# Pixel norms as fp32 products with a column of ones, and the high half copied from the normalised chunk

### Which function is being tuned?

```python
x = x + L0(gn(x), negative_dict)          # x: 16 x 512 x 64 x 64, fp32; gn: 32 groups
x = x + L1(gn(x), w_dw, w_pw, bn1, bn2)   # sign -> depthwise 3x3 -> bn -> sign -> 1x1 -> bn

def L0(x, negative_dict):                 # 512 dictionary rows of 512 channels
    f_norm = x / norm(x, axis=1)          # one norm for each pixel, over the channels
    d_norm = negative_dict / norm(negative_dict, axis=1)
    sim = einsum('bchw,nc->bnhw', f_norm, d_norm)
    dist = (1.0 - sim) * 0.5
    apm, index = min(dist, axis=1), argmin(dist, axis=1)
    replace_map = apm < 0.625
    return where(replace_map, negative_dict[index], x)
```

### Which lines change?

GpSimd sets up one more tile, a column of ones. `norms` multiplies each 128 x 128 piece of the sum of squares, as fp32 weights, by that column, so that four columns of `misc` hold the sums over the channels; `take_norm` copies the four. ScalarE's `high` reads `g_ring` and waits for its own earlier write of it, in place of normalising `X` again, and is issued after `mids` and `g_again`, just ahead of `square`.

```diff
+        ones = sb("ones", [P, 1], FP32)
...
+            pool.memset(ones[:], 1.0).then_inc(pool_setup, 1)
...
-            act.wait_ge(pool_setup, 4)
+            act.wait_ge(pool_setup, 5)
...
             def high(g, k):

                 at_least(act, sim_ok, NT * (g - 1))
-                a.activation(g_hi[:, g % 2, k], X[:, slot(g), k, block_px(g)], ACT.Identity,
-                             bias=aff_g[:, slot(g), 1, k:k + 1],
-                             scale=aff_g[:, slot(g), 0, k:k + 1]).then_inc(hi_ok, 1)
+                act.wait_ge(g_ok, KC * g + k + 1)
+                a.activation(g_hi[:, g % 2, k], g_ring[:, k % 2], ACT.Copy).then_inc(hi_ok, 1)
...
                 if g + 1 < BLOCKS:
                     norm_chunk(g + 1, t)
-                    high(g + 1, t)
                 for q, i in UNITS.get(step - 2, []):
                     mids(q, i, 1)
                     mids(q, i, 0)
                 if returned(step + 1):
                     g_again(*returned(step + 1))
                 if g + 1 < BLOCKS:
+                    high(g + 1, t)
                     square(g + 1, t)
...
             def take_norm(g):
                 dve.wait_ge(norm_ok, g + 1)
-                v.reduce_sum(n2[:, g % 2], misc[:].rearrange("p (t c) -> p t c", t=NT), AX.X).then_inc(norm_used, 1)
+                v.tensor_copy(n2[:, g % 2], misc[:, 0:NT]).then_inc(norm_used, 1)
...
-            pe.wait_ge(pool_setup, 4)
+            pe.wait_ge(pool_setup, 5)
...
                 for t in range(NT):
-                    last = t_.transpose(misc[:, t * P:(t + 1) * P], sq_sum[:, g % 2, t * P:(t + 1) * P],
-                                        ident[:])
+                    last = t_.matmul(misc[:, t:t + 1], sq_sum[:, g % 2, t * P:(t + 1) * P], ones[:],
+                                     start=True, stop=True)
                 last.then_inc(norm_ok, 1)
```

### Where does the old version spend its time?

The page is one execution under the profiler, slowest core; times in us unless marked ns, Lnnn a source line. Parts: engine busy times, 40 slices in busy tenths (PEclk is TensorE's granted clock), DMA queues, the critical chain, the costliest instruction groups (busy, mean ns, idle before and its releaser), DMA issues.

```text
span 2744.2 us, 44488 instructions
## 1 busy us (share of the span) xinstructions
PE 2662.0 (97%) x13936; PEld 1383.1 (50%) x13936; DVE 2357.2 (86%) x5319; ACT 2192.9 (80%) x3270; POOL 2189.1 (80%) x2189
## 2 busy tenths in 40 slices
PE   3989999999999999999999999999999999999998
PEld 1444555555555555555555555555555555555543
DVE  6998888888888888889888888888888888877775
ACT  5788887887888888887888888788788788888865
POOL 2888878888888888878888888887888888888864
PEclk9999999999999999999999999999999999999999
DMA  8344565656656556655655655565665665644433
GB/s 299 97 134 136 196 205 201 209 183 223 206 188 224 200 188 215 211 196 198 208 201 201 225 189 202 202 211 187 219 213 180 213 214 188 217 152 146 139 115 139
DMA packets 244668, 526.21 MB, mean 192 GB/s; under 512 B 22209, under 2 KB 22209, under 8 KB 244418
## 3 DMA queue, kind: packets, MB, share of 16 engines
q1 hardware_dynamic: 201792, 389.07, 39.6%
q0 software_dynamic: 40960, 134.25, 16.2%
q10 hardware_dynamic: 1682, 0.04, 0.0%
HBM read 389.06 MB, written 135.27 MB: 191 GB/s over the span
## 4 chain that ended last, share of the span: by engine, by line
PE 85%; DVE 7%; DMA 2%; issue 2%; POOL 2%; ACT 2%; SPq 0%; ACTq 0%; DVEq 0%; POOLq 0%
PE dwp L938 17%; PE pwp L955 15%; PE sim L894 14%; PE sim L896 14%; PE sim L895 14%; PE back L918 7%; DMA x_next<-in_x 2%; PE dwp L945 2%; PE misc L880 2%; DVE bn L649 2%; PE misc L907 1%; DVE back L744 1%; DVE X L752 1%; POOL rows L427 1%; DVE X L768 1%
## 5 line engine op out<-in xcount | busy, mean ns | idle before, releaser
L894 PE MATMUL sim<-dT_hi,g_hi 128*128 128x512 f16 x2048 | 777.1, 379 | 13.8 <-POOL g_lo L394 8.6
L896 PE MATMUL sim<-dT_hi,g_lo 128*128 128x512 f16 x2048 | 777.3, 380 | 0.0
L895 PE MATMUL sim<-dT_lo,g_hi 128*128 128x512 f16 x2048 | 777.2, 380 | 0.0
L517 ACT ACTIVATE sq_ring<-X,aff_q 128x512 f32<-128x512 f32 x512 | 412.1, 805 | 448.8 <-POOL sq_sum L387 448.8
L427 POOL DMA_INDIRECT rows<-table,row_at x512 | 493.1, 963 | 286.8 <-DVE row_at L736 160.0
L394 POOL TENSOR_TENSOR g_lo<-g_ring,g_hi 128x512 f16<-128x512 f32 x512 | 594.2, 1161 | 152.3 <-ACT g_hi L510 148.8
L938 PE MATMUL dwp<-plane,diag 128*128 128x512 bf16 x2304 | 545.7, 381 | 5.8 <-POOL plane L417 5.6
L717 DVE MAX8 tops<-sim 128x8 f32<-128x512 f32 x512 | 356.2, 696 | 218.7 <-PE sim L896 217.5
L955 PE MATMUL pwp<-mid,pw 128*128 128x512 fp8e4 x2048 | 483.7, 379 | 0.1
L524 ACT ACTIVATE g_sel<-X,aff 128x512 f32<-128x512 f32 x512 | 411.2, 803 | 6.5 <-DVE back L744 6.5
L503 ACT ACTIVATE g_ring<-X,aff_g 128x512 f32<-128x512 f32 x512 | 411.7, 804 | 2.9 <-DVE aff_q L708 1.6
(11 more groups left out here) (93 smaller groups left out, 3104.3 us busy)
## 6 DMA issues: line engine op xcount, KB each, us to landing
x_next<-in_x SPq DMA_DIRECT2D x448, 256.0 KB, 5.7
X<-in_x SPq DMA_DIRECT2D x96, 1024.0 KB, 6.7
out<-X SPq DMA_DIRECT2D x96, 1024.0 KB, 6.0
X<-in_x SPq DMA_DIRECT2D x64, 512.0 KB, 5.7
out<-X SPq DMA_DIRECT2D x64, 512.0 KB, 3.6
rows<-table,row_at POOLq DMA_INDIRECT x512, 5.7
rows<-in_L_conv_negative_dict SPq DMA_DIRECT2D x1, 1024.0 KB, 6.1
X<-in_L_conv_w_pw SPq DMA_DIRECT2D x1, 1024.0 KB, 8.6
```

What stands on the lines that cost most here:

```text
L517: a.activation(sq_ring[:, k % 2], X[:, slot(g), k, block_px(g)], ACT.Square, bias=aff_q[:, slot(g), 1, k:k + 1], scale=aff_q[:, slot(g), 0 ...
L894: t_.matmul(sim[t % 2][:], g_h, dT_hi[:, k], start=(k == 0), stop=False)
L895: t_.matmul(sim[t % 2][:], g_h, dT_lo[:, k], start=False, stop=False)
L896: last = t_.matmul(sim[t % 2][:], g_l, dT_hi[:, k], start=False, stop=(k == KC - 1))
```

### What were the times without the change?

| | |
|---|---|
| median of 3 runs | 2746.49 us |
| profiled execution, its own time | 2746.04 us |
| its span | 2744.2 us, granted TensorE clock 0.999 |
| busy: TensorE / VectorE / ScalarE / GpSimd | 2662.0 / 2357.2 / 2192.9 / 2189.1 us (97 / 86 / 80 / 80%) |
| chain that ended last, by engine | PE 85%, DVE 7%, DMA, issue, POOL and ACT 2% each |
| norm transposes on TensorE (L880) | 512, weight load 141 ns, matmul 273 ns median |
| norm reduction on VectorE (L712) | 128, 692 ns median |
| high half on ScalarE (L510) | 512, mean 801 ns |
| ScalarE's wait for the sum of squares | 448.8 us in 128 waits |

### What happened to the run time?

Run time went up by 1.3%.

The kernel after takes 2782.47 us (median of 4 runs, 2782.09 to 2783.11) against 2746.69 us before (4 runs): ratio 1.0132, 95% interval 1.0119 to 1.0145. It is 36 us slower. The profiled execution has a span of 2780.7 us against 2744.2, both at a granted clock of 0.999.

The account below looks back on a forecast made before the run. TensorE, busy 97% of the span, was taken to bound the kernel. From 2746 us, +45 for the norm products, -12 for VectorE's shorter read and 0 for ScalarE's copy gave about 2779 us, range 2742 to 2808.

Parts of the forecast that it names:

- TensorE sets the time and pays for additions almost in full: Where the norms are taken, TensorE is busy 97% of the span, so anything added to its stream is paid almost in full.
- Four products cost 0.78 us, +45 us: TensorE's norms: four fp32 products take 0.78 us where transposes took 0.43; 0.35 us more, times 128 blocks, +45 us.
- The bounds, 0.56 and 0.98 us: Least and most time for a block's four norm products on TensorE, giving +17 and +70 us over the kernel.
- the upper one: Most for four norm products on TensorE: 0.14 us plus six loads of 0.14, 0.98 us, giving +70 us.
- The lower bound: Least for four norm products on TensorE: 4 x 0.14 = 0.56 us, giving +17 us.
- VectorE's shorter read gives back about 12 us of the 70 it saves: VectorE's norm read: a 692 ns reduction becomes a copy near 143 ns, saving 70 us; TensorE's shorter waits count -12 us.
- The copied high half is worth 0: ScalarE's copy of the high half costs what the activation did and comes some 2 us later; ScalarE has slack, counted 0.
- The other side: TensorE's norm products: fp32 loads overlap, 0.10 us a product, VectorE gives back 15 us: 2731 us; chance of faster 0.20.

### Why was the prediction right?

The prediction was 2779 us (2742 to 2808) and the kernel takes 2782.47 us. The main cause of the measured loss: TensorE's four norm products take 0.81 us a block where four transposes took 0.43 us, 49 us over 128 blocks, because each fp32 product is two 128 x 128 weight loads of 0.111 us each that a matmul with one column does not hide. Where a load was hidden, at the first of a block's eight passes (one load and one matmul each), the pass took 0.03 us. With the same products on bf16 weights, one load each, the stretch was 0.10 us and the kernel took 2713.1 us; with each fp32 product issued twice it took 2891.9 us.

**TensorE sets the time and pays for additions almost in full.** Right. It was 97% busy; eight further passes a block, 115 us by the trace, cost 109.4 us.

**Four products cost 0.78 us, +45 us.** Right in mechanism, 0.03 us low in size; +49 us by the trace. The bounds, 0.56 and 0.98 us, were read from one fp32 group-mean product with four columns. The count behind the upper one was right: a first product of 0.14 us, its first load hidden behind the matmul ahead, and six more loads in the open. Only the price of those six was too high, 0.14 us for a measured 0.111 us. The lower bound let every product hide its first load, where only the first product of the four does; the others take 0.22 us. That 0.78 us fell so close to 0.81 is in part luck, since no reason was given for that point between the bounds. The Trainium skill, TensorE: Matmul & The Clock Gate, section "LDWEIGHTS (loading the stationary operand)", puts a load at its columns divided by 1.2 in ns, by which 128 columns would take an estimated 107 ns; the 111 ns of an fp32 pass are close to it. The bf16 pass of 25 ns is not, and the section "Weight-path perf modes — Fast Weight Load (FWL) and DoubleRow" of that page gives a possible reason: the faster load is on for 128 weights of any type but fp32. No run here shows that mode by itself.

**VectorE's shorter read gives back about 12 us of the 70 it saves.** The sum is right (48.6 less 36.5) and so is the place, the reason only half. The place is the product that spreads the mask of kept pixels, which has to wait until VectorE has read the norms out of the same bank: from one TensorE start to the next it was held up by 11.5 us in all before the change and by 0.2 us after it. But with the short read alone, transposes kept, 3.9 us of this stayed and the kernel took 2739.6 us against 2745.3, only 5.7 us less. The rest went only where TensorE's stretch was also longer: with bf16 weights, the read short but the block shorter, the mask's product was held up by 9.8 us again. How the 12 us divide between the two causes in the changed kernel was not settled: with the long read put back beside the products the kernel took 2812.9 us, but the gathered rows landed later and VectorE waited for input, so that it gives no price.

**The copied high half is worth 0.** Right in effect: with the products but without the copy the kernel took 2781.6 us, against 2782.5 with both. One step in it was wrong: "the ScalarE copy costs what the activation did". It takes 617 ns in place of 801, 94 us of ScalarE over 512 copies. The Trainium skill, ScalarE: Activation LUTs, section "What ACT_TABLE_LOAD costs", gives 186 ns + 0.833 ns an element with immediate scale and bias, and some 93 ns more for each per-partition operand read from a tile; the copy dropped two such operands, an estimated 186 ns by that section, and the measured 184 ns agree. The saving bought nothing, since ScalarE already waited 449 us for GpSimd. Nor was the copy quite free by itself: put alone into the kernel before, it made it about 4.3 us slower (2749.7 us against 2745.3). TensorE's wait for the low half rose from 8.6 to 13.0 us there, but it rose as well, to 11.8 us, with VectorE's short read alone, where the high half was not later, so the cause of the 4.3 us is not shown.

**The other side** (fp32 loads overlap one another, 2731 us) did not happen: after the first, the passes follow one another at 0.111 us, and a product with both loads in the open takes 0.22 us, not 0.10.

### What carries over to other kernels?

In a matmul with few moving columns the weight load can be the whole price: here an fp32 product with one column cost two loads of 0.111 us. So count loads and not columns, and read their price from one start to the next where nothing hides them; the recorded duration is not the price (192 ns recorded and 111 paid in fp32, 97 recorded and 25 paid in bf16). Moving a reduction from VectorE, 86% busy, into TensorE, 97% busy, lost, because it was dearer there than what it replaced: the same four products in bf16, which leave out the lower 16 bits of each sum, took 0.10 us against 0.43, and the kernel gained (2713.1 us against 2745.3). Time freed on an engine off the critical path is worth the waits that end on it: with the short read alone, 5.7 us of some 68 (692 less 161 ns, 128 times).

### What did the runs show of the hardware?

- Four fp32 transposes of 128 x 128 pieces kept a pace of 0.109 us with one load each, recorded at 141 ns; a true fp32 product of the same piece with one column took 0.222 us in two loads recorded at 192 ns. The product with fewer columns is the dearer one.
- The two prices are not of one kind. The load of the first fp32 pass started 0.21 us ahead, behind a 512-column matmul, and that pass took 0.03 us in place of 0.111. The first transpose's load started as early (1000.63 us, the transpose at 1000.85), and that transpose took 0.109 us like the others: hiding its load gained nothing.
- Weights read in place as bf16 from every second 16-bit half of an fp32 tile show loads of 97 ns, as the bf16 mask does, a single column read 128 times (98 ns), and a product every 25 ns.
- Gains and losses on TensorE arrived in unequal parts: 109 of 115 us when each fp32 product was issued twice, 36 of 49 us when products first took the place of the transposes, 69 of 91 us when their weights became bf16.
